# A tuned transformer layer: a new order of the engines' work behind the last attention step, and one output copy unsplit in two early units

### What is the reference?

```python
q, k, v = proj(Wq, bq), proj(Wk, bk), proj(Wv, bv)      # [B, H, S, 16]
q = rope(q) * 16 ** -0.5;  k = rope(k)
attn = softmax(q @ k.T)                                   # 1024 x 1024 per head
out = (attn @ v) -> [B, S, 256] @ Wo.T + bo
x = layernorm(x + out)
h = relu(x @ ternary(W1).T + b1)                          # 1024 wide
x = layernorm(x + h @ ternary(W2).T + b2)
```

### What does the change do?

Two things are changed. Behind the last step, TensorE, ScalarE, VectorE and GpSimd get another order of the same operations. On TensorE the last weighing comes ahead of `f2`; the output projection of quarter 2 is done before `f3`'s follow-up and before quarter 3's; `g0` and `g1` are laid between quarter 3's pieces and `turn_norm(2)`, and `g2`, `g3` behind `turn_norm(2)`; and the phases of the late layers are interleaved. On VectorE the norm of quarter 2 comes ahead of the sums of quarter 3, and the taking of `f3`'s hidden values comes behind the scaling of the last attention outputs. GpSimd splits the hidden values in another order and leaves two pairs of them to VectorE. In units 2 and 3 of the first batch, where step 1 has no jobs, the copy of the second half's `ob` is made in one piece of 512 columns ahead of the exponentials, in place of one piece of 256 ahead of them and one between.

```diff
-            def cross(pairs, outs, terms, phase, start=False, stop=False, tell=None):
+            def cross(pairs, outs, terms, phase, opens=(), stop=False, tell=None):
...
-                                                start=(start and n == 0), stop=(stop and n == len(terms) - 1))
+                                                start=(half in opens and n == 0), stop=(stop and n == len(terms) - 1))
...
-                elif (g, phase) == (3, 0):
-                    pe.wait_ge(s["exp_done"], B * G * HG * STEPS)
-                    pe.wait_ge(s["o_taken"], B * G * QH)
                 terms = [[(late_tokens(low_heads, g, half ^ phase), wo_sb[:, 0, :]) for half in range(2)]]
-                cross([f"sums {g}"], sums_of(g), terms, phase, start=phase == 0)
+                cross([f"sums {g}"], sums_of(g), terms, phase, opens=(0, 1) if (g, phase) == (2, 0) else ())
...
             def mid_output(phase):
 
                 if phase == 1:
                     pe.wait_ge(s["mid_done"], 1)
                     pe.wait_ge(s["more_weights"], 96)
+                    pe.wait_ge(s["exp_done"], B * G * HG * STEPS)
+                    pe.wait_ge(s["o_taken"], B * G * QH)
                 outs = [None, None]
                 terms = [[]]
                 for half in range(2):
                     tl = half ^ phase
                     outs[tl] = sums_of(2 + half)[tl]
                     terms[0].append((mid_heads[:, tl * P:(tl + 1) * P], mid_wo))
-                cross(["sums 2", "sums 3"], outs, terms, phase)
-
-            def high_output(g, phase):
+                cross(["sums 2", "sums 3"], outs, terms, phase, opens=(1,))
+
+            def high_output(g, phase, last=False):
 
                 pe.wait_ge(s["high_scaled"], g - 1)
                 terms = [[(late_tokens(high_heads, g, half ^ phase), high_wo) for half in range(2)]]
-                cross([f"sums {g}"], sums_of(g), terms, phase, stop=phase == 1, tell="t3_ready" if phase else None)
+                cross([f"sums {g}"], sums_of(g), terms, phase, stop=last, tell="t3_ready" if last else None)
...
             def late_second(g, part, phase):
 
                 pair = second_layer_at[g]
                 hidden = range(part * FT // 2, (part + 1) * FT // 2)
-                first, last = (part, phase) == (0, 0), (part, phase) == (1, 0)
-                if phase == part:
+                first, last = (part, phase) == (0, 0), (part, phase) == (1, g - 2)
+                if phase == (part if g == 2 else 0):
...
             frees = batch(B - 1, last=True)
             end = B - 1
+            weigh(end, G - 1, STEPS - 1)
             frees = run(("tail", (end, 1), "f2"), frees)
-            weigh(end, G - 1, STEPS - 1)
+            turn_denominators()
+            mid_output(1)
+            spread_reciprocals()
             frees = run(("tail", (end, 1), "f3"), frees)
-            turn_denominators()
+            high_output(2, 1)
+            mid_output(0)
+            high_output(2, 0, last=True)
             low_output(3, 0)
+            high_output(3, 0)
+            frees = run(("tail", (end, 1), "g0"), frees)
             low_output(3, 1)
-            spread_reciprocals()
-            mid_output(1)
-            mid_output(0)
-            for g in (2, 3):
-                for phase in range(2):
-                    high_output(g, phase)
-            for name in ("g0", "g1", "g2", "g3"):
-                frees = run(("tail", (end, 1), name), frees)
+            high_output(3, 1, last=True)
+            frees = run(("tail", (end, 1), "g1"), frees)
             turn_norm(2)
-            for phase in range(2):
-                late_first(2, 0, phase)
-                late_first(2, 1, phase)
+            frees = run(("tail", (end, 1), "g2"), frees)
+            frees = run(("tail", (end, 1), "g3"), frees)
+            late_first(2, 0, 0)
             turn_norm(3)
-            for phase in range(2):
-                late_first(2, 2, phase)
-                late_first(2, 3, phase)
-            for phase in range(2):
-                late_first(3, 0, phase)
-                late_first(3, 1, phase)
+            late_first(2, 0, 1)
+            late_first(2, 1, 0)
+            late_first(2, 2, 0)
+            late_first(2, 1, 1)
+            late_first(2, 3, 0)
+            late_first(2, 2, 1)
+            late_first(2, 3, 1)
+            late_first(3, 0, 0)
+            late_first(3, 0, 1)
+            late_first(3, 1, 0)
+            late_first(3, 2, 0)
+            late_first(3, 1, 1)
+            late_first(3, 2, 1)
             late_second(2, 0, 0)
+            late_first(3, 3, 0)
             late_second(2, 0, 1)
-            for phase in range(2):
-                late_first(3, 2, phase)
-                late_first(3, 3, phase)
+            late_first(3, 3, 1)
             late_second(2, 1, 1)
+            late_second(3, 0, 0)
             late_second(2, 1, 0)
-            late_second(3, 0, 0)
+            late_second(3, 1, 0)
             late_second(3, 0, 1)
             late_second(3, 1, 1)
-            late_second(3, 1, 0)
...
+                        in_pieces = jobs_at(b, g, 0, tail) or jobs_at(b, g, 1, tail)
                         for at in taken:
-                            take_outputs(*at, 0, NQ // 2)
+                            take_outputs(*at, 0, NQ // 2 if in_pieces else NQ)
                         exps(b, g, st_, 0)
                         exps(b, g, st_, 1)
-                        for at in taken:
-                            take_outputs(*at, NQ // 2)
+                        if in_pieces:
+                            for at in taken:
+                                take_outputs(*at, NQ // 2)
...
             take_turned(B - 1, 2, turned_at(2), h1_t_of[2][0])
-            take_last_hidden(2, 0)
-            take_last_hidden(2, 1)
             take_turned(B - 1, 3, turned_at(3), h1_t_of[3][0])
-            for n in range(2, FT // 2):
-                take_last_hidden(2, n)
-            for n in range(FT // 2):
-                take_last_hidden(3, n)
+            for g in (2, 3):
+                for n in range(FT // 2):
+                    take_last_hidden(g, n)
...
+            def late_second_statistics(g, tl):
+
+                statistics(B - 1, g, tl, "t6_taken", result_of(B - 1, g), st2, "2_done")
+
             def late_second_moments(g):
 
-                for tl in range(TL):
-                    statistics(B - 1, g, tl, "t6_taken", result_of(B - 1, g), st2, "2_done")
                 moments_of(B - 1, g, st2, mv2, "2_done")
...
-            def late_hidden_low(g):
-
-                n = FT // 2 - 1
+            def late_hidden_low(g, n):
+
...
             last_batch()
-            for p in range(2):
-                take_hidden(B - 1, 1, 2 + p, job[1][:, p * TQ:(p + 1) * TQ])
             dve.wait_ge(s["den_turned"], 1)
             nc.vector.reciprocal(high_rden, ms[2][:, 0:HG * NQ // P]).then_inc(s["den_inverted"], 1)
             dve.wait_ge(s["spread_done"], 1)
@@ -1668,31 +1672,38 @@
             for n in range(2):
                 columns = slice(n * TQ, (n + 1) * TQ)
                 nc.vector.tensor_tensor(high_heads[:, columns], sc[0][:, columns], at_st[1][:, columns], ALU.mult).then_inc(s["high_scaled"], 1)
+            for p in range(2):
+                take_hidden(B - 1, 1, 2 + p, job[1][:, p * TQ:(p + 1) * TQ])
             late_sums(2)
             late_moments(2)
+            late_norm(2)
             late_sums(3)
-            late_norm(2)
             late_moments(3)
+            take_turned_low(B - 1, 2, turned_at(2), h1_t_of[2])
+            late_norm(3)
             late_second_sums(1, job, h1b)
-            late_second_moments(1)
-            late_norm(3)
-            take_turned_low(B - 1, 2, turned_at(2), h1_t_of[2])
-            late_second_norm(1)
             take_last_hidden(2, 0)
+            take_turned_low(B - 1, 3, turned_at(3), h1_t_of[3])
             take_last_hidden(2, 1)
-            take_turned_low(B - 1, 3, turned_at(3), h1_t_of[3])
+            late_second_statistics(1, 0)
             take_last_hidden(2, 2)
             take_last_hidden(2, 3)
-            late_hidden_low(2)
-            for n in range(FT // 2):
-                take_last_hidden(3, n)
-            late_hidden_low(3)
-            late_second_sums(2, pairs_of[second_layer_at[2]], h1b_of[2])
-            late_second_moments(2)
-            late_second_norm(2)
-            late_second_sums(3, pairs_of[second_layer_at[3]], h1b_of[3])
-            late_second_moments(3)
-            late_second_norm(3)
+            late_hidden_low(2, 2)
+            late_second_statistics(1, 1)
+            take_last_hidden(3, 0)
+            late_second_moments(1)
+            take_last_hidden(3, 1)
+            take_last_hidden(3, 2)
+            late_second_norm(1)
+            take_last_hidden(3, 3)
+            for n in (2, 3):
+                late_hidden_low(3, n)
+            for g in (2, 3):
```

(22 more changed lines are left out.)

### What does the profiler show before the change?

One profiled execution on the slowest core, in us unless ns is written; L12 is line 12 of the kernel. 1 busy time (PEld: TensorE's weight loads), 2 busy tenths in 40 slices (PEclk: granted clock), 3 DMA queues, 4 the chain that ended last, 5 costly groups with the idle time before them and its releaser, 6 DMA issues.

```text
span 3276.4 us, 82328 instructions
## 1 busy us (share of the span) xinstructions
PE 3233.7 (99%) x31110; PEld 1783.1 (54%) x31110; DVE 2981.8 (91%) x5710; ACT 2528.0 (77%) x4963; POOL 2161.4 (66%) x2457
## 2 busy tenths in 40 slices
PE   6999999999999999999999999999999999999998
PEld 4445555555555555555555555555555555555555
DVE  7889999999999999999999999999999999999993
ACT  3778777777777777777777777778777777777774
POOL 2576766766766766766767767667667667664455
PEclk7999999999999999999999999999999999999999
DMA  8445354454354454454454453453553553543411
GB/s 215 110 100 120 82 113 108 95 117 110 92 117 106 96 117 103 98 117 96 102 117 101 101 117 97 105 117 89 110 118 83 114 113 89 117 104 76 98 58 35
DMA packets 312712, 342.02 MB, mean 104 GB/s; under 512 B 77372, under 2 KB 259964, under 8 KB 312316
## 3 DMA queue, kind: packets, MB, share of 16 engines
q1 hardware_dynamic: 311740, 335.97, 45.0%
q10 hardware_dynamic: 576, 0.79, 0.2%
HBM read 196.41 MB, written 140.24 MB: 103 GB/s over the span
## 4 chain that ended last, share of the span: by engine, by line
PE 96%; DMA 1%; DVE 1%; issue 1%; ACT 1%; POOL 1%; SPq 0%; ACTq 0%; POOLq 0%; DVEq 0%
PE ob L1043 30%; PE sc L1025 29%; PE job L781 26%; PE ms L1013 10%; PE job L832 0%; ACT prob L1179 0%; PE ms L889 0%; DVE mxp L1611 0%; DMA qa<-qk_parts 0%; PE sc L781 0%; DMA os_<-wv 0%; SPq L476 0%; DVE mxp L1359 0%; DMA maxima<-nm 0%; DMA qk_parts<-parts 0%
## 5 line engine op out<-in xcount | busy, mean ns | idle before, releaser
L1359 DVE TENSOR_REDUCE mxp<-ms 128x1 f32<-128x512 f32 x4064 | 2618.9, 683 | 224.5 <-PE ms L1013 178.7
L1179 ACT ACTIVATE prob<-sc 128x512 f32<-128x512 f32 x4096 | 2225.4, 597 | 629.5 <-PE sc L1025 603.9
L1025 PE MATMUL sc<-qa,ka 50*128 50x512 f32 x4096 | 1537.6, 443 | 2.2 <-ACT prob L1179 1.1
L1013 PE MATMUL ms<-ka,qa 48*128 48x512 f32 x4064 | 1534.4, 446 | 2.9 <-DVE mxp L1611 2.2
L1025 PEld LDWEIGHTS sc<-qa,ka 50*128 50x128 f32 x4096 | 686.7, 184 | 1062.4 <-ACT prob L1179 917.5
L1043 PE MATMUL ob<-prob,v_sb 128*17 128x512 f32 (+1 forms) x8528 | 1086.9, 581 | 2.9 <-ACT at_st L1186 2.6
L1013 PEld LDWEIGHTS ms<-ka,qa 48*128 48x128 f32 x4064 | 682.9, 184 | 10.3 <-DVE mxp L1359 4.1
L1727 POOL TENSOR_TENSOR ve<-mv,eps_sb 128x2 f32<-128x2 f32 x123 | 24.2, 197 | 475.2 <-DVE mv L1386 475.2
L1748 POOL TENSOR_TENSOR hid_r<-hid,hid_r 128x512 fp32r<-128x512 f32 x248 | 318.7, 1285 | 19.8
L1043 PEld LDWEIGHTS ob<-prob,v_sb 128*17 128x17 f32 x8528 | 141.4, 95 | 267.0 <-issue 266.6
L781 PEld LDWEIGHTS job<-h_t,w_sb 64*128 64x128 f32 x3968 | 268.3, 185 | 26.9 <-issue 2.3
(11 more groups left out here) (251 smaller groups left out, 2783.8 us busy)
## 6 DMA issues: line engine op xcount, KB each, us to landing
qk_parts<-parts SPq DMA_DIRECT2D x122, 512.0 KB, 4.3
ka<-qk_parts SPq DMA_DIRECT2D x378, 128.0 KB, 4.7
qa<-qk_parts SPq DMA_DIRECT2D x378, 128.0 KB, 7.4
attention<-at_st SPq DMA_DIRECT2D x127, 256.0 KB, 2.9
v_sb<-v_ones SPq DMA_DIRECT2D x68, 272.0 KB, 8.4
v_ones<-v_st SPq DMA_DIRECT2D x64, 272.0 KB, 2.4
xn<-x SPq DMA_DIRECT2D x63, 256.0 KB, 5.0
out<-y SPq DMA_DIRECT2D x63, 256.0 KB, 4.6
```

The costliest lines, as they stand in the source:

```text
L1013: nc.tensor.matmul(ms[upto(b, g, NS1, at) % MS_BANKS][:, :], operand(qa, b, unit_, j, ROWS)[:, qt * P:(qt + 1) * P], operand(ka, b, unit_, ...
L1025: nc.tensor.matmul(sc[upto(b, g, HG * STEPS, n) % SC_BANKS][:, :], operand(ka, b, unit_, j, ROWS + MROWS)[:, tt * P:(tt + 1) * P], operand ...
L1179: nc.scalar.activation(prob[st_ % 2][:, j, :], sc[upto(b, g, HG * STEPS, n) % SC_BANKS][:, :], ACT.Exp).then_inc(s["exp_done"], 1)
L1359: nc.vector.reduce_max(mxp[(b * G + g) % 2][:, kh, j * TT + qt:j * TT + qt + 1], ms[upto(b, g, NS1, at) % MS_BANKS][:, :], AX.X).then_inc( ...
```

### How fast was the old version?

| | |
|---|---|
| median of 3 runs | 3281.15 us (3280.34 to 3282.1) |
| the profiled execution, own time | 3278.23 us |
| the profiled execution, span in the trace | 3276.4 us |
| PE (TensorE matmuls) busy | 3233.7 us, 99% |
| PEld (weight loads) busy | 1783.1 us, 54% |
| DVE (VectorE) busy | 2981.8 us, 91% |
| ACT (ScalarE) busy | 2528.0 us, 77% |
| POOL (GpSimd) busy | 2161.4 us, 66% |
| mean granted TensorE clock | 0.992 of full speed |

### Did it help?

New time over old: 0.9967, so close to no change.

The changed kernel takes 3270.68 us as the median of 7 runs (3267.78 to 3272.8), where the kernel before takes 3281.15 us beside it (7 runs, 3279.47 to 3285.29). The ratio is 0.9967 with a 95% interval of 0.9956 to 0.9979: faster by 0.33%, 10.5 us. The forecast was 3278.2 us in a range down to 3275.6 us.

The account below looks back on a forecast made before the run. The prediction took TensorE to set the end nearly everywhere. It summed 2.5 us at the gap ahead of quarter 2's first layer, about 0.5 us from phases and last split, and nothing for the copy: 3 us, 3278.2 us, between 3275.6 and 3280.8.

Parts of the forecast that it names:

- the stretch behind the last step is short, and TensorE's 4.30 us wait is what can be won there: Behind the last step: 42 us, 1.3% of the time; the one large TensorE gap is 4.30 us ahead of quarter 2's first layer.
- g2 and g3, laid into that wait, win some 2 us: Gap ahead of quarter 2's first layer: g2 and g3, half of quarter 1's second layer, fill about 2 us of it.
- a norm taken and turned earlier another microsecond: Same gap: quarter 2's norm ahead of quarter 3's sums, and turned earlier, should shorten it by another microsecond.
- quarter 2's norm itself hardly moves: Behind the last step: VectorE's later taking and GpSimd's later splits and power keep the norm near its start at 3244.58 us.
- interleaved phases and a shorter last split give half a microsecond: Behind the last step: interleaved phases and the shorter last split win about half a microsecond.
- the late splits could hold up g1 and quarter 2's norm: Strongest way to a slower end: late splits delay g1, GpSimd's power and quarter 2's turning, giving 3283 us; over 0.2% slower: 0.02.
- the unsplit copy is worth nothing: First batch, two units: 0 to 0.5 us either way, since the exponentials start later; taken as nothing.
- a wait costs its own length: TensorE's waits: not stated in the prediction, which counts idle time in microseconds and has no clock term.

### Why was the prediction wrong?

The forecast was 3278.2 us, a gain of 3 us; measured was a gain of 10.5 us (ratio 0.9967, 0.9956 to 0.9979), and a gain of over 0.2% had been given a chance of 0.06. The main cause of the gain is the order behind the last step, worth 5.5 us by itself (the kernel before with only the new order: 3275.97 us beside 3281.5 us). It starts quarter 2's first layer 4.92 us sooner. In it the place of one VectorE task, the low part of quarter 2's transposed tokens, is the largest single effect that a run shows (2.0 us when only it is moved in the kernel before, 4.7 us when only it is put back in the changed one); the rest is that quarter 2's output projection and transposes come sooner. The second cause is the copy in one piece, 3.3 us by itself (3278.2 us beside 3281.5 us). The prediction failed in two terms: it counted 2.5 us for the gap ahead of that layer, where 4.92 us were won, and it put the copy at nothing.

The steps of the prediction, one by one:

- **That the stretch behind the last step is short, and TensorE's 4.30 us wait is what can be won there.** Right in the main. From the end of the last exponential to the end of the span it took 44.85 us before and 39.49 us after, and 4.92 of these 5.36 us are won ahead of quarter 2's first layer; the wait itself went from 4.30 to 0.26 us.
- **That g2 and g3, laid into that wait, win some 2 us, a norm taken and turned earlier another microsecond, and that quarter 2's norm itself hardly moves, 2.5 us in all.** This is the mis-sized term, and it misses a cause. What the wait ended on was VectorE: the high part of the transposed tokens was ready at 3247.82 us and VectorE began the low part at 3250.61 us, 2.79 us later, behind quarter 1's statistics and quarter 3's norm; after, it was 0.69 us. So 2.10 of the 4.92 us lie there, in a step that the prediction doesn't have. The transposes follow the norm 1.34 us sooner, as g2 and g3 are no longer ahead of them. And the norm did move, by 1.54 us, which the prediction had put at nothing: quarter 2's residual sums come 2.30 us sooner, and 0.76 us of it is lost again.
- **The same step, by the runs that change one task.** With only the low part moved ahead of quarter 1's statistics and quarter 3's norm in the kernel before, the layer starts 2.96 us earlier and the stretch is 2.03 us shorter. With only that task put back in the changed kernel, the layer starts 3.78 us later and the stretch grows by 4.68 us, from 39.49 to 44.17 us. With only the transposes put back behind g2 and g3, the layer starts 0.57 us later and the stretch grows by 0.32 us. The parts do not simply add: the place of the low part is worth 2.0 us in the old order and 4.7 us in the new, where the transposes come before g2 and g3 and a late low part has to wait for both and for quarter 1's sums behind them. The earlier output projection was not run by itself. The Trainium skill, page TensorE: Matmul & The Clock Gate, section "Architectural detail: the array is 16× 32×32, not 1× 128×128", says that VectorE and ScalarE take their instructions strictly in order. By that rule a ready task waits behind one that isn't; the trace agrees: within the 2.79 us VectorE idled for 0.66 us, waiting for GpSimd's power for quarter 3, with the low part ready behind it.
- **That interleaved phases and a shorter last split give half a microsecond.** The size is about right, but its cause is not shown, as no run changed these alone: from the layer's start to quarter 2's last sums it took 14.87 us before and 14.80 us after, and the closing part gave 0.4 us. TensorE was granted its full clock in that stretch after and not before, and GpSimd's splits, 1.26 to 1.44 us each, are on its chain now. It splits five of the eight pairs of late hidden values after and six before; VectorE takes three in place of two.
- **That the late splits could hold up g1 and quarter 2's norm.** They did, by less than a microsecond each, and the rest of the order made up for it. TensorE waited 0.28 to 0.29 us for a split ahead of the second layer of quarter 1. The norm of quarter 2 was held by some 0.76 us (an estimate: VectorE's last small step ahead of GpSimd's power took 0.93 us in place of 0.17 us and ended 0.03 us behind GpSimd's late subtraction), and TensorE waited 0.46 us for it ahead of the transposes.
- **That the unsplit copy is worth nothing.** Wrong. The profile had TensorE, the engine that sets the end, waiting 1.30 us for the copy's second piece in each of the two units. The forecast set against it that the exponentials start 0.2 us later, but with ScalarE busy for only 77% of the span most of the two waits was won all the same. The steps around the copies took 95.04 us before and 93.00 us after, and 93.01 us with the copy alone changed; the medians say 3.3 us.
- **That a wait costs its own length.** Assumed without saying so. The granted clock shows that a wait can cost more, though not always. In the kernel before it fell behind the 4.30 us wait, here in slices from quarter 2's first layer on (TensorE's busy time and count, granted clock, DMA share, GB/s):

```profile
3249.42:3251.42 2.00, 0.00 (x1) 1.00 0.00 0
3251.42:3253.42 2.00, 2.00 (x22) 0.62 0.05 15
3253.42:3255.42 2.00, 2.00 (x26) 0.53 0.37 124
3255.42:3257.42 2.00, 2.00 (x38) 1.00 0.00 0
```

and in the changed kernel it did not:

```profile
3243.06:3245.06 2.00, 1.84 (x30) 1.00 0.00 0
3245.06:3247.06 2.00, 2.00 (x39) 1.00 0.03 8
```

In the kernel with the copy alone changed, whose end is that of the kernel before, the layer started at the same moment (19.89 us against 19.87 us), the clock fell sooner and stayed at half longer, and the end stretch was 1.08 us longer, 45.93 us against 44.85 us:

```profile
3248.76:3250.76 2.00, 0.00 (x1) 0.65 0.00 0
3250.76:3252.76 2.00, 2.00 (x18) 0.50 0.05 16
3252.76:3254.76 2.00, 2.00 (x28) 0.50 0.38 123
3254.76:3256.76 2.00, 2.00 (x26) 0.64 0.00 0
```

The Trainium skill, page TensorE: Matmul & The Clock Gate, section "HAM oscillation — how this bites in real kernels", says that idle stretches of TensorE let its clock fall, so that the work behind them starts at half speed; the trace agrees (0.62 and 0.53 behind 4.30 us of idling, 0.53 behind 4.07 us with the low part put back).

What the half clock cost in the trace of the kernel before is not shown. With only the low part moved ahead there the clock stayed at full behind the layer's start, and yet it took 25.91 us from there to the end of the span, against 24.98 us before: another chain set the end.

What stays open is the last part of the size. The traces of the two kernels differ by 7.4 us in the places that were changed, the medians by 10.5 us, and by 10.2 us when it was measured again. The single trace of the kernel before is of an execution 2.9 us under its median. Two traces with its code in one of the two places show what a slower execution can hold: half clock behind a 1.30 us wait for the copy, which cost 2.8 us, and 1.08 us more with a longer half clock behind the long gap. The times without a trace point the same way: of 33 executions of the kernel before, the 12 with a mean granted clock of 0.991 took 3282.7 us on average, the 20 with 0.992 took 3280.6 us, and the one with 0.993 took 3278.9 us, where the changed kernel's 13 had 0.992 to 0.994. That such events make up the missing 3 us is likely, but it was only argued; no trace of a median execution of the kernel before was taken, and the interval of the ratio, 6.9 to 14.4 us of gain, holds 7.4 us too.

### What carries over to other kernels?

When the bounding engine waits, look at what the engine that releases it was doing between the moment its input was ready and the moment it began: if it was at something less urgent, one line moved on that engine can win more than moving a job on the waiting one (2.0 to 4.7 us against 0.3 us here). A wait of the bounding engine that stands in the profile is not to be put at nothing because the operation behind it is small: here 2.6 us of waits gave 2.0 us in the traces. And a wait of a few microseconds on TensorE also puts its clock at risk, so that closing it may win more than the trace of one lucky execution shows.

### What did the runs show of the hardware?

TensorE's granted clock fell to half, the 1.2 GHz level, behind a wait as short as 1.30 us, but in one only of the six such waits for a copy in the three traces that have them; it cost 2.8 us, twice the wait. Behind the other waits of 1.27 to 1.33 us (the other five, and one each ahead of quarter 2's first layer with the transposes put back behind g3 and with the low part moved ahead) the clock stayed at full, 2.4 GHz. Behind waits of 4.07 to 4.30 us it fell in each of the three traces that have them (the kernel before, the kernel with only the copy changed, and the changed kernel with the low part put back), at a moment that differed: with only the copy changed it was at 0.65 already in the last 2 us of the wait. The start-up scatters as well: with nothing changed in it, the first output copy began between 100.82 and 103.79 us, at 100.82 and 101.58 us where the granted clock from 70 to 80 us was 0.73 and 0.70, and at 102.57 us or later in the six traces where it was 0.50.

A small step of VectorE took longer beside GpSimd: the same operation on 128x2 values took 0.17 us where GpSimd was idle, and 0.93 us beside GpSimd's subtraction of 128x512 values, in each of the five traces that have the new order, always ending 0.03 us behind it. That the one holds the other is read from these ends; no run shows it by itself.
